# VectorE multiplies the messages before it builds the next gather's selection matrix

## The chip, the cores and the metric

The kernel runs on one core of a Trainium2 chip. The core has five engines that run their own instruction streams and meet only at semaphores: TensorE (PE in the profile, its weight loads PEld), VectorE (DVE), ScalarE (ACT), GpSimd (POOL) and SyncE (SP, which here only issues transfers). The metric is the device time of one execution in microseconds (us); lower is better. The kernel before has a median of 2307.05 us over three runs (2303.33 to 2308.21).

## The reference

The work is one layer of a graph network on 6,250 nodes with 256 channels and 100,000 edges. The part that matters here is the message passing over the edges:

```
filt = silu(rbf @ Wf1 + bf1) @ Wf2 + bf2        # per edge, 20 -> 256 -> 256
msg  = x[col] * filt                            # col = dst, the edges are sorted by it
agg  = segment_sum(msg, row)                    # row = src, in no order
h    = silu(agg @ Wu1 + bu1) @ Wu2 + bu2        # then a batch norm over the nodes
```

A linear attention with a gate ("mix") is computed from the same normalized rows, the two are added to x, and a slice attention ("ffn") follows. These later parts are not touched.

## The kernel before

The program has six stages, one after the other, each a block with a barrier at its end: `opening`, `messages_and_attention`, `update_nodes`, `slice_tokens`, `slice_attention`, `slice_output`. The change is in the second one, which runs from about 227 us to 1782 us.

**The tiling.** The edges are cut into 98 chunks of 1,024, and a chunk into four pairs (`PAIRS`), each of two tiles of 128 edges: 392 pairs. The loop runs over pairs. A pass (`group`) is 14 chunks, so 56 pairs; the first and the last pass are written out in straight code, the five between them are one hardware loop. Every engine runs the same loop over pairs in its own order. Index c is a chunk, j a pair in it, p the parity of c.

**What happens to a pair.** These are the names that the rows show:
- `spread` (`indicate`, L1159, VectorE): a 0/1 matrix that says which of 128 nodes in a window each edge wants. Two buffers, by j % 2.
- `gather` (L967, TensorE): two matmuls of `window` with `spread` as weights; they pick the node rows for each edge.
- `copy_rows` (L1096, ScalarE): out of PSUM into `gathered`.
- `hidden` (L957, TensorE), `silu` (L1070, ScalarE): the first layer of the edge filter, once per pair.
- `filt` (L977 and L979, TensorE): the second layer, six matmuls (ten in the trace), into one of two PSUM banks.
- `message` (L1195, VectorE): `msg` = filter times gathered rows. It waits for `filt`, `copy_rows` and, two pairs back, `merge`.
- `high_half` (L1089, ScalarE), `low_half` (L1164, VectorE): the message split into a rounded part and its rest.
- `equal` (L1174, VectorE): `same`, the 0/1 matrix of edges with equal source.
- `merge` (L991, TensorE): four matmuls that sum messages with equal source inside a tile; `copy_sums` (L1078, ScalarE) brings them to `summed`.
- `out_rows` (L1184 `redirect`, L1187 `out_idx`, VectorE): the target rows.
- `scatter` (L924, GpSimd): two indirect DMAs per pair that add the sums to one of four tables in HBM. A scatter waits until the one before it into the same table has landed. `copy_sums` of a chunk waits for the scatters of two chunks earlier, so the engines can be at most two chunks, 16 scatters, ahead of GpSimd. The first five chunks use two tables only.

**The order on the engines.** It is written out by hand. In slot j TensorE does gather(j+1), filt(j), a `hidden`, merge(j-1) and then a bit of the mix part. ScalarE does copy_rows(j+1), every second slot the rounding of the edge attributes (L1085), silu, high_half(j), copy_sums(j-1). VectorE does spread(j+2), message(j), same, low_half(j), every second slot the rest of the attributes (L1150), out_rows(j-1), and its bit of the mix part. So TensorE's gather in slot j+1 reads the `spread` that VectorE wrote in slot j.

**The mix part** is laid along the same loop (`output(s, place)`, 56 places in a pass). At 14 of the places TensorE has extra matmuls: 2 for the gate's hidden layer (L1026), 4 for the gate (L1034), 4 for the query (L1041), 4 for the projection (L1050 and L1052). VectorE has its own extra work at places near them (L1222, L1231, L1240, L1248).

Of the kernel before, what the change touches and what calls it, by code (L numbers as in the profile page):

```python
# [689 lines left out]
def is_first(v):  # L690
    return isinstance(v, int) and v == 0
# [21 lines left out]
def messages_and_attention(nc, sem, sb, g):  # L713
# [87 lines left out]
    with nc.Block() as block:  # L801
# [342 lines left out]
        def _(dve):  # L1144
            V = nc.vector

            def low_attr(c, h):

                dve.wait_ge(attr_rounded, 2 * c + h + 1)
                V.tensor_tensor(attr_parts[64:SPAN, h, :], attr[64:SPAN, h, :],  # L1150
                                attr_parts[64:SPAN, h, :].bitcast(F32), ALU.subtract).then_inc(attr_ready, 1)

            def indicate(c, j):

                if j % 2 == 0:
                    dve.wait_ge(drow_in[j // 2], 16 * (c + 1))
                if not (is_first(c) and j < 2):
                    dve.wait_ge(gath_made, PAIRS * c + j - 1)
                V.tensor_scalar(spread[:, j % 2, :], dst_row[:, j // 2, ds(j % 2 * PC, PC)],  # L1159
                                g.window_row[:, ds(PAIRS * c + j, 1)], None, ALU.is_equal).then_inc(spread_ready, 1)  # L1160

            def low_half(c, j):
                dve.wait_ge(high_ready, PAIRS * c + j + 1)
                V.tensor_tensor(msg_low[:, j % 2, :, 0:C], msg[:, j % 2, :, :], msg_high[:, j % 2, :, 0:C].bitcast(F32),  # L1164
                                ALU.subtract).then_inc(low_ready, 1)

            def equal(i, p, j):

                c = 2 * i + p
                if j == 0:  # L1170
                    dve.wait_ge(row_in[p], 16 * i + 16)
                if not is_first(i):
                    dve.wait_ge(sum_made, PAIRS * (c - 2) + j + 1)
                V.tensor_tensor(same[:, p, 2 * j:2 * j + 2, :], src_row[:, p, ds(j * PC, PC)].rearrange("p (t n) -> p t n", n=P),  # L1174
                                g.src_f[:, ds(c * ET + 2 * j, 2)].unsqueeze(2).to_broadcast([P, 2, P]),
                                ALU.is_equal).then_inc(same_ready, 1)

            def out_rows(c, p, j):

                dve.wait_ge(sum_ready, PAIRS * c + j + 1)
                here = ds(c * ET + 2 * j, 2)
                V.scalar_tensor_tensor(out=redirect[:, j % 2, :], in0=summed[p][:, ds(2 * j, 2), C], scalar=g.first_limit[:, 0:1],  # L1184
                                       in1=g.to_trash[:, here], op0=ALU.is_gt, op1=ALU.mult).then_inc(redirected, 1)
                dve.wait_ge(redirected, PAIRS * c + j + 1)
                V.tensor_tensor(out_idx[:, here], redirect[:, j % 2, :], g.src_f[:, here], ALU.add).then_inc(out_ready, 1)  # L1187

            def message(c, j):
                dve.wait_ge(gath_copied, PAIRS * c + j + 1)  # L1190
                dve.wait_ge(late_in[j], 32 * (c + 1))
                dve.wait_ge(filt_made, PAIRS * c + j + 1)
                if not (is_first(c) and j < 2):
                    dve.wait_ge(sum_made, PAIRS * c + j - 1)
                V.tensor_tensor(msg[:, j % 2, :, :], fps[j % 2][:].rearrange("p (t c) -> p t c", c=C),  # L1195
                                gathered[:, j, :, :], ALU.mult).then_inc(msg_ready, 1)

            def chunk(i, p, last, work):
                c = 2 * i + p
                for j in range(PAIRS):  # L1200
                    if j < 2:
                        indicate(c, j + 2)
                    elif not last:
                        indicate(c + 1, j - 2)
                    message(c, j)
                    if not last:
                        equal(i + p, 1 - p, j)
                    low_half(c, j)
                    if not last and j % 2 == 0:
                        low_attr(c + 1, j // 2)  # L1210
                    if j:
                        out_rows(c, p, j - 1)
                    elif not is_first(c):
                        out_rows(c - 1, 1 - p, PAIRS - 1)
                    work(j)
# [47 lines left out]
            for j in range(PAIRS):  # L1263
                equal(0, 0, j)
            along(dve, chunk, output)
            out_rows(NCH - 1, 1, PAIRS - 1)

# [935 lines left out]
```

## Time and profile before

| what | value |
|---|---|
| median of three runs | 2307.05 us (2303.33 to 2308.21) |
| the profiled execution | 2303.33 us |
| its span, first to last instruction | 2301.6 us |
| mean granted TensorE clock | 0.945 of full speed |
| TensorE busy (weight loads) | 1950.2 us, 85% (1587.6 us, 69%) |
| VectorE busy | 1602.5 us, 70% |
| ScalarE busy | 1353.8 us, 59% |
| GpSimd busy | 1462.0 us, 64% |
| GpSimd's scatters (L924), 784 | 1257.3 us busy, 314.1 us idle just before them |
| low_half (L1164), 392 | 272.6 us busy, 173.8 us idle before, for ScalarE's high half |
| message (L1195), 392 | 267.5 us busy, 64.4 us idle before, 59.7 of it for `filt` |

The busy shares are means over six stages with different limits; for this change only the stage from 227 us to 1782 us counts. Idle time of an engine is put down to whatever released it last. A row of the timeline gives the start in us, the duration in us, the engine and line, what is written and read, how many instructions were merged in the row, and in brackets the idle time of the engine before it. The ends of matmuls are modelled.

### The profile page before, as it was taken

How to read it: one execution, taken by the hardware profiler on the slowest of the kernel's cores; microseconds unless marked ns; L12 is line 12 of the kernel's file. 1: busy time of each engine (PE TensorE's matmuls, PEld its weight loads, DVE VectorE, ACT ScalarE, POOL GpSimd, SP SyncE). 2: the span in 40 equal slices, each digit the busy share in tenths (PEclk: the TensorE clock that was granted, in tenths of full speed). 3: DMA queues.
4: the chain of work that ended last, by engine and by line, in shares of the span. 5: the costliest groups of instructions: out<-in, count | busy, mean ns of one | idle time of the engine just before them, and what ended most of it. 6: DMA issues, size and time to landing. Idle time of an engine off the chain costs nothing. (4 is left out here: it accounts for less than half of the span.)

```text
span 2301.6 us, 41285 instructions
## 1 busy us (share of the span) xinstructions
PE 1950.2 (85%) x10226; PEld 1587.6 (69%) x10226; DVE 1602.5 (70%) x3624; ACT 1353.8 (59%) x2428; POOL 1462.0 (64%) x991
## 2 busy tenths in 40 slices
PE   1777879989989998899889889988994486899878
PEld 1545657767877777687777777776773365688668
DVE  4663656768767877777787768777773467899745
ACT  0433656667767766776677677667762364466423
POOL 1120457888888888888888888888888460355400
PEclk9888999999999999999999999999997796899979
DMA  6435978888889888998988898898887881000002
GB/s 184 182 138 192 296 165 141 153 177 162 159 161 174 162 152 176 164 163 150 187 159 160 150 186 159 155 164 166 160 153 100 246 287 45 1 0 0 20 19 94
DMA packets 306126, 337.33 MB, mean 147 GB/s; under 512 B 35430, under 2 KB 269399, under 8 KB 305808
## 3 DMA queue, kind: packets, MB, share of 16 engines
q0 software_dynamic: 112896, 102.81, 36.2%
q1 hardware_dynamic: 187088, 227.31, 32.9%
q10 hardware_dynamic: 5888, 4.40, 0.8%
q8 instruction: 89, 1.46, 0.3%
q14 instruction: 165, 1.35, 0.2%
HBM read 179.32 MB, written 155.07 MB: 145 GB/s over the span
## 5 line engine op out<-in xcount | busy, mean ns | idle before, releaser
L924 POOL DMA_INDIRECT sums<-summed,out_idx x784 | 1257.3, 1604 | 314.1 <-issue 203.0
L979 PE MATMUL bank<-wf,hidT 128*128 128x256 f32 x3136 | 801.7, 384 | 0.0
L979 PEld LDWEIGHTS bank<-wf,hidT 128*128 128x128 f32 x3136 | 547.0, 192 | 54.7
L1070 ACT ACTIVATE hidT<-bank,bf 128x512 f32<-128x512 f32 x392 | 269.7, 688 | 232.3 <-PE bank L957 225.6
L1164 DVE TENSOR_TENSOR msg_low<-msg,msg_high 128x512 fp32r<-128x512 f32 x392 | 272.6, 695 | 173.8 <-ACT msg_high L1089 173.8
L1195 DVE TENSOR_TENSOR msg<-bank,gathered 128x512 f32<-128x512 f32 x392 | 267.5, 682 | 64.4 <-PE bank L979 59.7
L1089 ACT ACTIVATE msg_high<-msg 128x512 fp32r<-128x512 f32 x392 | 247.4, 631 | 110.1 <-DVE msg L1195 105.5
L977 PE MATMUL bank<-gnn_bf_halves,ones 128*128 128x256 f32 x784 | 298.0, 380 | 0.0
L1078 ACT ACTIVATE summed<-pair 128x516 f32<-128x516 f32 x392 | 230.7, 589 | 101.2 <-DMA sums<-summed,out_idx 100.6
L967 PE MATMUL bank<-window,spread 128*128 128x256 f32 x784 | 197.4, 333 | 75.4 <-DVE spread L1159 45.7
L1096 ACT ACTIVATE gathered<-bank 128x512 f32<-128x512 f32 x392 | 231.9, 592 | 36.5 <-PE bank L967 28.5
L957 PE MATMUL bank<-attr_parts,wf_parts 84*128 84x512 f32 x392 | 222.7, 568 | 34.1 <-DVE attr_parts L1150 28.3
L991 PE MATMUL pair<-msg_high,same 128*128 128x258 f32 x784 | 211.3, 291 | 36.7 <-ACT summed L1078 28.6
L967 PEld LDWEIGHTS bank<-window,spread 128*128 128x128 f32 x784 | 124.5, 191 | 149.0 <-issue 101.4
L991 PE MATMUL pair<-msg_low,same 128*128 128x258 f32 x784 | 204.9, 282 | 0.0
L1159 DVE TENSOR_SCALAR spread<-dst_row,window_row 128x256 fp32r<-128x256 int16 x392 | 161.1, 411 | 56.3 <-issue 28.0
L991 PEld LDWEIGHTS pair<-msg_high,same 128*128 128x128 f32 x784 | 150.2, 192 | 61.4 <-issue 40.0
L1174 DVE TENSOR_TENSOR same<-src_row,src_f 128x256 fp32r<-128x256 int16 x392 | 161.7, 413 | 0.0
L991 PEld LDWEIGHTS pair<-msg_low,same 128*128 128x128 f32 x784 | 150.1, 191 | 14.8
L977 PEld LDWEIGHTS bank<-gnn_bf_halves,ones 128*128 128x128 f32 x784 | 150.8, 192 | 10.8
L1150 DVE TENSOR_TENSOR attr_parts<-attr,attr_parts 20x512 fp32r<-20x512 f32 x196 | 134.3, 685 | 11.5 <-ACT attr_parts L1085 5.3
L1184 DVE SCALAR_TENSOR_TENSOR redirect<-summed,first_limit,to_trash 128x2 f32<-128x2 f32 x392 | 86.1, 220 | 70.4 <-ACT summed L1078 65.0
(327 smaller groups left out, 2899.1 us busy)
## 6 DMA issues: line engine op xcount, KB each, us to landing
window<-xn_halves SPq DMA_DIRECT2D x392, 128.0 KB
sums<-gate SPq DMA_DIRECT2D x32, 800.0 KB, 7.9
src_row<-id_rows SPq DMA_DIRECT2D x98, 256.0 KB, 4.4
dst_row<-id_rows SPq DMA_DIRECT2D x196, 128.0 KB, 4.6
part<-sums SPq DMA_DIRECT2D x48, 512.0 KB, 6.0
attr<-attr_T SPq DMA_DIRECT2D x588, 40.0 KB
xn_halves<-xn_halves SPq DMA_DIRECT2D x7, 1792.0 KB, 6.5
sums<-summed,out_idx POOLq DMA_INDIRECT x784
```

What stands on the lines that cost most here:

```text
L924: nc.gpsimd.indirect_dma_start(g.sums_dram[k], bass.IndirectOffsetOnAxis(ap=out_idx[:, ET * c + t:ET * c + t + 1], axis=0), summed[c % 2][ ...
L957: T.matmul(hps[:], g.wf1_parts[:, ds(f * P, P)], attr_parts[:, h, :], start=True, stop=True).then_inc(hid_made, 1)
L967: mm = T.matmul(gps[:, ds(t * C, C)], spread[:, j % 2, ds(t * P, P)], window[:, j, :], start=True, stop=True)
L977: T.matmul(out, g.ones2[:], g.bf2[:], start=True, stop=False)
L979: mm = T.matmul(out, hidT[:, j // 2, f, ds((2 * (j % 2) + t) * P, P)], g.wf2[:, f, :], start=False, stop=f == CB - 1)
L991: mm = T.matmul(sps[:, t, 0:XW], same[:, p, 2 * j + t, :], half[:, j % 2, t, :], start=k == 0, stop=k == 1)
L1070: A.activation(hidT[:, h, f, :], hps[:], ACT.Silu, bias=g.bf1[:, f:f + 1]).then_inc(hid_ready, 1)
L1078: A.activation(summed[p][:, ds(2 * j, 2), :], sps[:, :, 0:XW], ACT.Copy).then_inc(sum_ready, 1)
L1089: A.activation(msg_high[:, j % 2, :, 0:C], msg[:, j % 2, :, :], ACT.Copy).then_inc(high_ready, 1)
L1096: A.activation(gathered[:, j, :, :], gps[:].rearrange("p (t c) -> p t c", c=C), ACT.Copy).then_inc(gath_copied, 1)
L1164: V.tensor_tensor(msg_low[:, j % 2, :, 0:C], msg[:, j % 2, :, :], msg_high[:, j % 2, :, 0:C].bitcast(F32), ALU.subtract).then_inc(low_read ...
L1195: V.tensor_tensor(msg[:, j % 2, :, :], fps[j % 2][:].rearrange("p (t c) -> p t c", c=C), gathered[:, j, :, :], ALU.mult).then_inc(msg_read ...
```

## The change

In VectorE's loop over pairs, `message` now stands ahead of `indicate` (which builds `spread`). Nothing is added or removed.

```diff
             def chunk(i, p, last, work):
                 c = 2 * i + p
                 for j in range(PAIRS):
+                    message(c, j)
                     if j < 2:
                         indicate(c, j + 2)
                     elif not last:
                         indicate(c + 1, j - 2)
-                    message(c, j)
                     if not last:
                         equal(i + p, 1 - p, j)
                     low_half(c, j)
```

On VectorE, in the first chunk, slots j = 2 and j = 3, before. `e_filt_made` is counted up by `filt`, `e_gath_made` by `gather`, `e_high_ready` by ScalarE's high half, `e_sum_ready` by `copy_sums`, `e_drow_in0` by the load of the chunk's destinations:

```order
L1159 TENSOR_SCALAR spread<-dst_row,window_row 128x256 [waits e_gath_made,e_drow_in0]
L1195 TENSOR_TENSOR msg<-bank,gathered 128x512 [waits e_filt_made,e_sum_made,e_late_in2,e_gath_copied]
L1174 TENSOR_TENSOR same<-src_row,src_f 128x256
L1164 TENSOR_TENSOR msg_low<-msg,msg_high 128x2x256 [waits e_high_ready]
L1150 TENSOR_TENSOR attr_parts<-attr,attr_parts 20x512 [waits e_attr_rounded]
L1184 SCALAR_TENSOR_TENSOR redirect<-summed,first_limit,to_trash 128x2 [waits e_sum_ready]
L1187 TENSOR_TENSOR out_idx<-redirect,src_f 128x2 [waits e_redirected]
L1159 TENSOR_SCALAR spread<-dst_row,window_row 128x256 [waits e_gath_made]
```

The same place in the changed kernel:

```order
L1195 TENSOR_TENSOR msg<-bank,gathered 128x512 [waits e_filt_made,e_sum_made,e_late_in2,e_gath_copied]
L1159 TENSOR_SCALAR spread<-dst_row,window_row 128x256 [waits e_gath_made,e_drow_in0]
L1174 TENSOR_TENSOR same<-src_row,src_f 128x256
L1164 TENSOR_TENSOR msg_low<-msg,msg_high 128x2x256 [waits e_high_ready]
L1150 TENSOR_TENSOR attr_parts<-attr,attr_parts 20x512 [waits e_attr_rounded]
L1184 SCALAR_TENSOR_TENSOR redirect<-summed,first_limit,to_trash 128x2 [waits e_sum_ready]
L1187 TENSOR_TENSOR out_idx<-redirect,src_f 128x2 [waits e_redirected]
L1195 TENSOR_TENSOR msg<-bank,gathered 128x512 [waits e_filt_made,e_sum_made,e_late_in3,e_gath_copied]
```

`spread` has moved behind an instruction that waits for `filt` of the same slot. TensorE's order is the same in both kernels. One slot of it, from one gather to the next (the first line's `e_spread_ready` is counted up by L1159):

```order
L967 MATMUL bank<-window,spread 128x256 [waits e_gath_copied,e_window_in0,e_spread_ready]
L967 MATMUL bank<-window,spread 128x256
L977 MATMUL bank<-gnn_bf_halves,ones 128x256 [waits e_msg_ready,e_hid_ready]
L979 MATMUL bank<-wf,hidT 128x256 x2
L977 MATMUL bank<-gnn_bf_halves,ones 128x256
L979 MATMUL bank<-wf,hidT 128x256 x2
L957 MATMUL bank<-attr_parts,wf_parts 128x512 [waits e_hid_ready,e_attr_ready]
L991 MATMUL pair<-msg_high,same 128x258 [waits e_sum_ready,e_same_ready,e_low_ready]
L991 MATMUL pair<-msg_low,same 128x258
L991 MATMUL pair<-msg_high,same 128x258
L991 MATMUL pair<-msg_low,same 128x258
L967 MATMUL bank<-window,spread 128x256 [waits e_gath_copied,e_window_in1,e_spread_ready]
```

Nothing moves here; the gather at the end of the piece stands behind the `spread` of the slot that the piece shows.

## Rows read from the trace of the kernel before

**Rows 1.** Waits of the whole span: engine, line, releaser, us, times, longest.
```profile
DVE msg_low L1164 <- ACT msg_high L1089: 173.8, 392, 2.4
...
POOL sums L924 <- DVE out_idx L1187: 34.6, 19, 23.0
...
PE bank L967 <- DVE spread L1159: 45.7, 78, 1.6
```

**Rows 2.** Groups by line: count, busy us, mean ns, idle before.
```profile
L924 POOL DMA_INDIRECT sums<-summed,out_idx x784 | 1257.3, 1604 | 314.1 <-issue 203.0
```

**Rows 3.** Windows, messages (L1195) only: stretch, us, busy (count), clock, DMA share, GB/s.
```profile
462.30:683.60 221.30, 38.18 (x56) 0.98 0.88 162
683.60:1329.50 645.90, 114.59 (x168) 0.99 0.90 164
1329.50:1540.30 210.80, 38.16 (x56) 1.00 0.90 164
1540.30:1750.00 209.70, 37.63 (x56) 0.99 0.89 161
```

**Rows 4.** Timeline of one slot, 909.8 to 913.5 us.
```profile
909.86 0.55 DVE L1159 TENSOR_SCALAR spread<-dst_row,window_row 128x256 fp32r<-128x256 int16 x1
...
910.33 0.67 DVE L1195 TENSOR_TENSOR msg<-bank,gathered 128x512 f32<-128x512 f32 x1
...
910.46 0.50 PE L967 MATMUL bank<-window,spread 128*128 128x256 f32 x2
...
910.92 0.41 DVE L1174 TENSOR_TENSOR same<-src_row,src_f 128x256 fp32r<-128x256 int16 x1
...
911.90 1.02 PE L979 MATMUL bank<-wf,hidT 128*128 128x256 f32 x4
...
912.88 0.35 DVE L1159 TENSOR_SCALAR spread<-dst_row,window_row 128x256 fp32r<-128x256 int16 x1
...
913.14 0.68 DVE L1195 TENSOR_TENSOR msg<-bank,gathered 128x512 f32<-128x512 f32 x1
...
913.48 0.40 PE L967 MATMUL bank<-window,spread 128*128 128x256 f32 x2
```

**Rows 5.** Groups by line: `spread`, the attributes' rest, and the mix part's scaling.
```profile
L1159 DVE TENSOR_SCALAR spread<-dst_row,window_row 128x256 fp32r<-128x256 int16 x392 | 161.1, 411 | 56.3 <-issue 28.0 <-DVE res_stage L1248 9.6 <-DMA dst_row<-id_rows 9.2
L1150 DVE TENSOR_TENSOR attr_parts<-attr,attr_parts 20x512 fp32r<-20x512 f32 x196 | 134.3, 685 | 11.5 <-ACT attr_parts L1085 5.3
...
L1231 DVE TENSOR_SCALAR res_stage<-res_stage,sum_scale,sum_shift 128x256 f32<-128x256 f32 x49 | 21.6, 476 | 0.0
```

**Rows 6.** Timeline of TensorE, gathers around a query and a projection slot.
```profile
992.83 0.40 PE L967 MATMUL bank<-window,spread 128*128 128x256 f32 x2
996.89 0.63 PE L967 MATMUL bank<-window,spread 128*128 128x256 f32 x1
...
1076.55 0.50 PE L967 MATMUL bank<-window,spread 128*128 128x256 f32 x2 [0.96 <-DVE spread L1159]
...
1081.34 0.58 PE L967 MATMUL bank<-window,spread 128*128 128x256 f32 x2
```

**Rows 7.** Timeline around the jump back to the loop's start.
```profile
1103.17 0.47 PE L967 MATMUL bank<-window,spread 128*128 128x256 f32 x2
...
1110.56 0.49 PE L967 MATMUL bank<-window,spread 128*128 128x256 f32 x2 [3.83 <-issue]
...
1114.75 0.69 DVE L1195 TENSOR_TENSOR msg<-bank,gathered 128x512 f32<-128x512 f32 x1 [1.58 <-PE bank L979]
...
1115.25 0.40 PE L967 MATMUL bank<-window,spread 128*128 128x256 f32 x2
```

**Rows 8.** Timeline of the stage's end, on ScalarE, VectorE and GpSimd.
```profile
1754.57 0.60 ACT L1078 ACTIVATE summed<-pair 128x516 f32<-128x516 f32 x1 [2.77 <-DMA sums<-summed,out_idx]
...
1755.46 0.16 DVE L1187 TENSOR_TENSOR out_idx<-redirect,src_f 128x2 int32<-128x2 f32 x1
...
1780.32 1.55 POOL L924 DMA_INDIRECT sums<-summed,out_idx  x1 [0.30 <-issue]
```

## The prediction

> **What bounds the kernel now.** I read the waits first, then the groups by line, then windows, then a few slots of the timeline. The stage in question runs from the first message at 227.5 us to the last scatter. Its slowest engine is GpSimd. A scatter lasts 1604 ns on average [rows 2] and the next follows 0.30 us later even when nothing holds it [rows 8], so a pair needs 2 x (1.60 + 0.30) = 3.81 us, and a pass of 56 pairs 213 us. The messages, made on VectorE, come at 645.9 / 3 = 215.3 us per pass in the loop's middle [rows 3]: the others keep step with GpSimd, they don't pass it. How far they are ahead is seen at the end: the last `out_idx` starts at 1755.46 us, the last scatter ends at 1780.32 + 1.55 = 1781.87 us [rows 8], 26.4 us later, though that pair's own two scatters take 3.8. ScalarE's last copy of sums had even waited 2.77 us for a scatter to land [rows 8]. GpSimd waited for an `out_idx` only 34.6 us in all, 23.0 of them once, at the start [rows 1].
>
> Two things follow. Making VectorE or TensorE faster can gain little. Making them slower is free only up to a point: they have to lose more than GpSimd's slack and the lead of some 22 us before it shows, and from there every us counts.
>
> **What the change does on VectorE.** 392 times `low_half` waited for ScalarE's high half, 173.8 us in all [rows 1], 0.44 us each. Only `same` stood between message and `low_half`. Now `spread` stands there too: it costs 0.41 us on average [rows 5], so it fills that hole, and a slot of VectorE becomes up to 0.4 us shorter. Read from VectorE alone the change is a gain of 392 x 0.41 = 161 us of VectorE time.
>
> **What it does to TensorE.** `spread` for pair j+2 now stands behind message(j), and message(j) waits for filt(j). TensorE's next instruction group, gather(j+2), needs that `spread`, and filt(j+1) is queued behind the gather. That closes a ring which before didn't exist: gather, filt, message, spread, gather. Its length is the least time a slot can take:
> - from the gather's start to the end of filt: 910.46 to 911.90 + 1.02 = 912.92, 2.46 us [rows 4]
> - from there to the message's start at 913.14: 0.22 us [rows 4]
> - from the message's start to the next VectorE instruction's start: 910.33 to 910.92, 0.59 us [rows 4]
> - `spread` itself: 0.35 us at 912.88, 0.55 at 909.86 [rows 4], on average 0.41 [rows 5]; I take the average
> - from the end of `spread` (909.86 + 0.55 = 910.41) to the gather at 910.46: 0.05 us [rows 4]
>
> The sum is 3.73 us. A slot in which nothing held TensorE took 910.46 to 913.48, 3.02 us [rows 4]. Within the ring, `hidden` and merge run on TensorE while VectorE works on message and `spread`; they are hidden, and about 0.7 us of TensorE's time is lost per slot. In 78 slots TensorE waited for `spread` already, 45.7 us in all [rows 1], because VectorE was late; that wait is now there nearly always.
>
> Does anything in VectorE's slot exceed 3.73? From message to message it was 913.14 - 910.33 = 2.81 us in a slot without attributes [rows 4]; with them it is 0.69 more [rows 5], 3.5, and both included the wait that now goes. So only slots with extra mix work exceed: of the four with the scaling, 2 x 0.476 = 0.95 us more [rows 5], the two with attributes, by 0.7 us each, 1.4 us per pass.
>
> **The sum over a pass.** Of 56 slots:
> - 14 have extra matmuls on TensorE. They stand after merge, where TensorE would otherwise wait for `spread`. A query slot took 996.89 - 992.83 = 4.06 us, a projection slot 1081.34 - 1076.55 = 4.79 us [rows 6]. Both are over 3.73 and so stay. With eight (gate, query) at 4.06 and six (projection, hidden) at 4.79: 61.2 us.
> - 2 lie around the jump to the loop's start: 1103.17 to 1115.25, 12.08 us. There filt is slow, and the message came at 1114.75; the gather after it now comes at 1114.75 + 0.59 + 0.41 + 0.05 = 1115.80. So 12.6 us [rows 7].
> - 40 at 3.73: 149.2 us.
> - VectorE's excess: 1.4 us.
>
> Together 224.4 us against 215.3 now, 9.1 us more. TensorE and VectorE become slower than GpSimd's 213, and so the bound.
>
> **The sum over the stage.** The first pass I leave: its start is set by scatters into two tables, and its later slots already came no faster than the new ring lets them, held back by GpSimd. Four passes with a jump: 4 x 9.1 = 36.4. The sixth has no jump back: 224.4 - (12.6 - 2 x 3.73) = 219.3 against 210.8 [rows 3], 8.5. The last has one interval less, 215.6 against 209.7 [rows 3], 5.9. In all the last message comes 50.8 us later. The first of these passes uses up much of the lead. Once it is gone, GpSimd ends 0.16 + 0.30 + 1.84 + 1.55 = 3.85 us after the last `out_idx` starts instead of 26.4: 22.6 us come back. The last copy of sums no longer waits its 2.77 us [rows 8]. 50.8 - 22.6 - 2.8 = 25.4 us. After the stage nothing changes.
>
> The profiled execution took 2303.33 us (span 2301.6) and becomes 2328.7. It was the fastest of three; against the median of 2307.05 the forecast is 2332.5 us, 1.1% slower. I round up to 2334, since extra mix work other than the scaling was put at nothing.
>
> **What else is moved.** SyncE's load of destinations waits for `spread` instructions which now come up to 0.6 us later in their slot; the rows are used two slots on, over 7 us, and VectorE waited for that load 9.2 us in all [rows 5], so I put it at nothing. ScalarE gets its message no later than before. The two buffers of `spread` wait for a gather two slots back, long done.
>
> **A rule of the skill on the third term.** The row has the instruction behind a message start 0.59 us after it while the message lasts 0.67 [rows 4], so they overlap by 0.08. The Trainium skill, "VectorE: DVE Perf Modes", section "The DRAIN you can't avoid", says that the next operation does not start until the pipeline has emptied, though one that isn't held may start earlier. By the strict form the ring would be 3.81 and the time 0.08 x 240 = 19 us more; the trace does not agree with it for these two instructions.
>
> **Rivals.**
> - *GpSimd stays the bound.* VectorE's slot really is shorter, TensorE gets `spread` early enough, and the slots average what they do now. The place is the ring, the price is nought, at most a gain of the 34.6 - 23.0 = 11.6 us that GpSimd waited for `out_idx` [rows 1]: 2295 to 2307. For it: VectorE was the last to be waited for in the slots with a wait for `spread`. Against it: the ring's 2.46 + 0.22 us are read before either VectorE term. It decides at the point where the 25.4 us are gone: 25.4 / 6 / 40 = 0.11 us, a ring of 3.62 or less. With `spread` at its shortest, 0.35, the ring is 3.67: still 11 us slower. Also here belongs that the change doesn't do what it says, since messages seldom waited for `spread` alone. Chance 0.14, of which 0.05 for a gain over 0.2%.
> - *Every spread pays more.* Behind a message `spread` starts only when that has ended (+0.08), or it always falls into the bad phase (0.55 instead of 0.41). 240 slots of 3.73 make 19 to 34 us: 2353 to 2368. For it: both lengths are in the rows. Chance 0.21.
> - *The clock falls more often.* TensorE idles in every slot now. After the jump's idle 3.83 us its clock fell, and from gather to message took 1114.75 - 1110.56 = 4.19 us instead of 2.68 [rows 4, 7]. If ten slots of each of six passes ran so: 60 x 1.5 = 90 us, 2424. Against it: idle times of 0.96 us left the next slots at full speed [rows 6], and the passes show 0.98 to 1.00 [rows 3]. Chance 0.07.
>
> **Chances and range.** The forecast has 0.58; its own range is 2318 to 2350, from `spread` at 0.35 to one in which it costs 0.07 more. A difference under 0.2% (4.6 us) can't be told from none. Faster 0.05; same 0.12, from the first rival and the forecast's lower tail; slower 0.83. The range 2308 to 2368 reaches into the first rival and takes in the second.
>
> **What would show it.** In the profile after: TensorE waiting for `spread` in most slots, 0.6 to 0.7 us each, some 170 us in all; the wait of `msg_low` for ScalarE near zero; messages waiting for filt instead; 224 us per pass; the last scatter 4 to 6 us behind the last `out_idx` instead of 26; GpSimd waiting for `out_idx`. If GpSimd's end is still 20 us behind, the first rival holds, and if `spread` behind a message starts later than 0.59 us, the second.

## The result, and the profile after

The changed kernel takes 2348.86 us (median of four, 2346.89 to 2350.79) against 2307.63 us (median of four, with one more run of the kernel before): ratio 1.0182, 95% interval 1.0165 to 1.0200. It is 41 us slower. The forecast was 2334 us, slower, with a range up to 2368. The sign and the mechanism came out; the size was 27 us forecast and 41 measured, and the part on the prediction says where the rest went.

The groups by line of the kernel after (line, engine, what, count, busy us, mean ns, idle before it and what ended it):

```profile
L1195 DVE TENSOR_TENSOR msg<-bank,gathered 128x512 f32<-128x512 f32 x392 | 270.8, 691 | 346.7 <-PE bank L979 292.9 <-issue 38.9 <-DVE res_stage L1248 6.4
...
L967 PE MATMUL bank<-window,spread 128*128 128x256 f32 x784 | 207.0, 346 | 199.3 <-DVE spread L1159 100.0 <-issue 71.1 <-DVE msg L1195 25.3
...
L1164 DVE TENSOR_TENSOR msg_low<-msg,msg_high 128x512 fp32r<-128x512 f32 x392 | 271.3, 692 | 52.5 <-ACT msg_high L1089 23.7 <-issue 1.9
...
L1159 DVE TENSOR_SCALAR spread<-dst_row,window_row 128x256 fp32r<-128x256 int16 x392 | 158.7, 405 | 0.0
```

VectorE's wait for ScalarE's high half fell from 173.8 us [rows 1] to 23.7: the good half of the change did what it does. In its place VectorE waits for `filt` before the message, 292.9 us where it was 59.7, and TensorE idles 199.3 us before its gathers, where it was 75.4:

```profile
L967 PE MATMUL bank<-window,spread 128*128 128x256 f32 x784 | 197.4, 333 | 75.4 <-DVE spread L1159 45.7
```

Of the 199.3 only 100.0 are put down to `spread`. In the kernel with the wait for `spread` moved last (below), whose time is the same, it is 189.0 of 204.1. All of VectorE's gain, and more, is spent waiting in the ring.

One slot without any other hold, after (timeline: start us, duration us, engine, line; brackets are idle time before):

```profile
987.58 0.50 PE L967 MATMUL bank<-window,spread 128*128 128x256 f32 x2 [0.81 <-DVE spread L1159]
...
990.25 0.69 DVE L1195 TENSOR_TENSOR msg<-bank,gathered 128x512 f32<-128x512 f32 x1 [0.89 <-PE bank L979]
990.86 0.34 DVE L1159 TENSOR_SCALAR spread<-dst_row,window_row 128x256 fp32r<-128x256 int16 x1
...
991.26 0.50 PE L967 MATMUL bank<-window,spread 128*128 128x256 f32 x2 [0.49 <-issue]
```

From gather to message 2.67 us (forecast 2.68), message to `spread` 0.61 (0.59), `spread` 0.34 (0.41 on average), to the next gather 0.06 (0.05): 3.68 us. Compare [rows 4], where the slot took 3.02 because the `spread` it needed stood ahead of the message.

The windows after, messages only, the same passes as in [rows 3] (stretch, us, busy and count, granted clock, DMA share, GB/s); the first row is the pass that [rows 3] doesn't show:

```profile
229.60:470.40 240.80, 38.67 (x56) 0.98 0.85 185
470.40:698.30 227.90, 38.70 (x56) 0.99 0.89 159
698.30:1381.00 682.70, 116.10 (x168) 0.99 0.87 156
1381.00:1604.00 223.00, 38.70 (x56) 1.00 0.87 156
1604.00:1820.60 216.60, 38.01 (x56) 1.00 0.87 155
```

A looped pass takes 682.7 / 3 = 227.6 us instead of 215.3. The clock is no lower than before, which settles that rival. And the lead over GpSimd is gone: it waited 84.8 us for an `out_idx`, where it was 34.6 [rows 1].

```profile
POOL sums L924 <- DVE out_idx L1187: 84.8, 59, 23.0
```

The end of the stage after:

```profile
1824.38 0.16 DVE L1187 TENSOR_TENSOR out_idx<-redirect,src_f 128x2 int32<-128x2 f32 x1
1825.62 1.54 POOL L924 DMA_INDIRECT sums<-summed,out_idx  x1 [0.30 <-issue]
...
1831.16 1.55 POOL L924 DMA_INDIRECT sums<-summed,out_idx  x1 [0.30 <-issue]
```

The last scatter ends 1832.71 - 1824.38 = 8.3 us behind the start of the last `out_idx`, where it was 26.4 [rows 8].

### The profile page after: what moved, and what is told of

The parts are those of the page before. It is cut to its first block and busy times, and to the rows that moved or that the text cites. A ratio compares the mean times of both kernels' runs of the same rounds, so it can differ in the third digit from the quotient of the medians.

```text
span 2348.7 us, 41320 instructions
## 1 busy us (share of the span) xinstructions
PE 1940.6 (83%) x10226; PEld 1598.6 (68%) x10226; DVE 1596.6 (68%) x3624; ACT 1355.0 (58%) x2428; POOL 1462.8 (62%) x991
## 5 line engine op out<-in xcount | busy, mean ns | idle before, releaser
L1195 DVE TENSOR_TENSOR msg<-bank,gathered 128x512 f32<-128x512 f32 x392 | 270.8, 691 | 346.7 <-PE bank L979 292.9
L967 PE MATMUL bank<-window,spread 128*128 128x256 f32 x784 | 207.0, 346 | 199.3 <-DVE spread L1159 100.0
L1164 DVE TENSOR_TENSOR msg_low<-msg,msg_high 128x512 fp32r<-128x512 f32 x392 | 271.3, 692 | 52.5 <-ACT msg_high L1089 23.7
L957 PE MATMUL bank<-attr_parts,wf_parts 84*128 84x512 f32 x392 | 231.9, 592 | 10.2 <-DVE attr_parts L1150 8.1
L1159 DVE TENSOR_SCALAR spread<-dst_row,window_row 128x256 fp32r<-128x256 int16 x392 | 158.7, 405 | 0.0
L1085 ACT ACTIVATE attr_parts<-attr 84x512 fp32r<-84x512 f32 x196 | 122.0, 623 | 16.2 <-DMA attr<-attr_T 16.1
```

The lines of the kernel that those rows point to most:

```text
L957: T.matmul(hps[:], g.wf1_parts[:, ds(f * P, P)], attr_parts[:, h, :], start=True, stop=True).then_inc(hid_made, 1)
L967: mm = T.matmul(gps[:, ds(t * C, C)], spread[:, j % 2, ds(t * P, P)], window[:, j, :], start=True, stop=True)
```

## The experiments

There are eleven kernels. Each ratio is to runs of the kernel before on the same chip, whose medians were 2310.72, 2308.12 and 2308.43 us.

### Opening the ring: four buffers for spread

The message stays first, but `spread` is built three pairs ahead instead of two, so the gather of the next slot no longer needs the one behind this slot's message.

```diff
-    spread = sb("spread", [P, 2, PC], F32R)
+    spread = sb("spread", [P, PAIRS, PC], F32R)
...
-                if not (is_first(c) and j < 2):
-                    dve.wait_ge(gath_made, PAIRS * c + j - 1)
-                V.tensor_scalar(spread[:, j % 2, :],
+                if not is_first(c):
+                    dve.wait_ge(gath_made, PAIRS * c + j - 3)
+                V.tensor_scalar(spread[:, j, :],
...
                     message(c, j)
-                    if j < 2:
-                        indicate(c, j + 2)
+                    if j < 1:
+                        indicate(c, j + 3)
                     elif not last:
-                        indicate(c + 1, j - 2)
+                        indicate(c + 1, j - 1)
```

(SyncE also issues each load of the destinations one slot earlier, and three `spread` are built before the loop.)

> The changed kernel with four buffers for spread instead of two, and spread built three pairs ahead instead of two, still behind the message; the loads of the destinations are issued one slot earlier. VectorE's order and work are the changed kernel's, but the ring gather, filt, message, spread, gather is opened by one slot. Ring theory: the whole loss goes, GpSimd is the bound again, 2295 to 2312 us (ratio to before 0.995 to 1.002), and TensorE hardly waits for spread. Rival, that a spread behind a message is bad in itself (VectorE's pipeline, the port shared with GpSimd, later highs and sums): it stays at 2335 to 2355 us.

Measured: 2299.65 us, ratio to before 0.9956 (0.9941 to 0.9970). The whole loss is gone. Its waits (engine, line, releaser, us, times, longest; the lines are shifted by 2):

```profile
ACT summed L1080 <- DMA sums<-summed,out_idx: 214.5, 155, 5.1
...
DVE msg L1197 <- PE bank L981: 111.8, 109, 7.7
...
DVE msg_low L1166 <- ACT msg_high L1091: 45.9, 63, 2.3
```

The wait for the high half stays short with the message first; TensorE waits for `spread` only 6.6 us in all. ScalarE now waits 214.5 us for scatters of two chunks before: the compute engines push against GpSimd. A `spread` behind the message isn't bad in itself.

### The same ring in the old order

VectorE keeps the order of the kernel before. TensorE's gather also waits for the `same` that stands behind the message, which no data needs.

```diff
                 for j in range(PAIRS):
+                    if not (is_first(c) and j == 0) and (j == 0 or not last):
+                        pe.wait_ge(same_ready, PAIRS * (c + 1) + j)
                     if j < PAIRS - 1:
                         gather(c, j + 1)
```

> The kernel before, its order of VectorE untouched (spread, message, same), with one more wait on TensorE: the gather of slot j+1 also waits for the same that VectorE makes in slot j behind the message. Nothing of the data needs it. It puts a ring of the same length into the old order: 2.67 to the message, 0.60, 0.41, 0.05, 3.73 us, with 0 to 0.25 us for one more register instruction. Ring theory: as slow as the changed kernel or slower, 2340 to 2385 us. Rival, that the cost lies in where spread stands or in VectorE's order: 2300 to 2312 us as before.

Measured: 2378.92 us, ratio 1.0296 (1.0275 to 1.0317). Two of its waits (lines of TensorE as before, those of VectorE shifted by 2), and its three middle passes:

```profile
PE bank L967 <- DVE same L1176: 217.1, 282, 1.8
...
DVE msg_low L1166 <- ACT msg_high L1091: 165.8, 392, 2.1
...
704.70:1402.20 697.50, 115.83 (x168) 0.99 0.86 152
```

With `spread` early, VectorE's order untouched and its old wait for the high half (165.8 us) in place, a dependence alone costs 2378.92 - 2310.72 = 68 us. So the loss is the dependence's, not the order's.

### The ring made longer

```diff
                     message(c, j)
+                    if not last:
+                        equal(i + p, 1 - p, j)
                     if j < 2:
                         indicate(c, j + 2)
                     elif not last:
                         indicate(c + 1, j - 2)
-                    if not last:
-                        equal(i + p, 1 - p, j)
```

> The changed kernel with spread one instruction later still, behind same. The ring gets longer by same's 0.27 us from start to start plus what two instructions less overlapped cost, 0.3 to 0.4 us. Ring theory: 45 of 56 slots lengthen, 7 passes, 0.3 to 0.4 us each: 95 to 125 us more than the changed kernel, 2445 to 2475 us. Rival, that only VectorE's total work and GpSimd count: no change against the changed kernel, 2349 us, since the same instructions are there.

Measured: 2414.81 us, ratio 1.0454 (1.0432 to 1.0476). The ratio is 0.027 above the changed kernel's, some 63 us: longer ring, more time, but less than I expected. Timeline of one slot, and the middle passes:

```profile
1011.29 0.69 DVE L1195 TENSOR_TENSOR msg<-bank,gathered 128x512 f32<-128x512 f32 x1 [0.59 <-PE bank L979]
1011.90 0.41 DVE L1174 TENSOR_TENSOR same<-src_row,src_f 128x256 fp32r<-128x256 int16 x1
1012.23 0.35 DVE L1159 TENSOR_SCALAR spread<-dst_row,window_row 128x256 fp32r<-128x256 int16 x1
...
717.30:1427.40 710.10, 116.22 (x168) 0.99 0.84 149
```

`spread` starts 0.94 us behind the message instead of 0.61. I had expected 45 slots to lengthen by 0.3 to 0.4 us. But over the three middle passes `spread` itself lasts 0.355 us on average instead of 0.410, so the ring grew by only 0.28, and the pass by 236.7 - 227.6 = 9.1 us, which is 33 slots' worth. A ring of 4.0 still hides under the query and gate slots of 4.06 us [rows 6], and under slots that VectorE had made long already.

### Half of the slots

Message first only for even j (slots that also have the attributes' rest), or only for odd j.

```diff
+                    if j % 2 == 0:
+                        message(c, j)
                     if j < 2:
                         indicate(c, j + 2)
                     elif not last:
                         indicate(c + 1, j - 2)
-                    message(c, j)
+                    if j % 2 != 0:
+                        message(c, j)
```

(For the odd kernel the 0s are 1s.)

> The message first only in slots with even j, those in which VectorE also has the attributes' rest; in odd slots spread stays first. In the kernel before the even slots took about 3.7 to 3.8 us when VectorE set the pace, the odd ones 3.0 to 3.1. The ring's 3.68 to 3.74 is no longer than an even slot was. Ring theory: next to nothing, ratio to before 0.997 to 1.003. A theory in which each message-first slot costs the same: half of the changed kernel's loss, 2328 us.

> The message first only in slots with odd j. They took 3.0 to 3.1 us and get the ring's 3.68 to 3.74; the even ones keep 3.7 to 3.8. Ring theory: nearly the whole loss or a little more, 2335 to 2355 us. A theory in which each message-first slot costs the same: half of it, 2328 us.

Measured: even 2303.12 us, ratio 0.9977 (0.9965 to 0.9990); odd 2348.23 us, ratio 1.0185 (1.0156 to 1.0213). The odd half alone costs as much as the whole change, the even half nothing. (The four runs of the odd kernel spread from 2338.93 to 2357.15 us.) The three middle passes, first of even, then of odd:

```profile
693.70:1340.40 646.70, 115.70 (x168) 0.99 0.90 164
```
```profile
700.80:1375.80 675.00, 115.99 (x168) 0.99 0.89 157
```

215.6 and 225.0 us per pass. How long such slots are when GpSimd doesn't hold them is seen in the kernel before with half of its scatters (next section; lines shifted by 3). From message to message an even slot took 884.27 - 880.66 = 3.61 us there, and the odd one behind it 887.11 - 884.27 = 2.84:

```profile
880.66 0.69 DVE L1198 TENSOR_TENSOR msg<-bank,gathered 128x512 f32<-128x512 f32 x1
...
884.27 0.69 DVE L1198 TENSOR_TENSOR msg<-bank,gathered 128x512 f32<-128x512 f32 x1
...
887.11 0.68 DVE L1198 TENSOR_TENSOR msg<-bank,gathered 128x512 f32<-128x512 f32 x1
```

A ring of 3.68 adds almost nothing to the first and 0.8 us to the second. A ring has a length, not a cost: it costs only where the slot was shorter than it. The even kernel alone would not show this, since GpSimd hides some 50 us (next section), about half of the 91. The odd kernel does: with half of the 91 it would have lost next to nothing too, and it lost all 41.

### Without half of the scatters

Of each pair only the first tile's sums are added to the tables; the second tile's scatter is left out, and GpSimd only counts the semaphore up.

```diff
+                    if t % 2:
+                        pool.sem_inc(added[k], 16)
+                        continue
                     nc.gpsimd.indirect_dma_start(
```

This was put into the kernel before, the changed one, the one with four buffers, and one with four buffers in the old order.

> The kernel before with every second scatter left out: of each pair only the first tile's sums are added to the tables, for the other GpSimd only counts the semaphore up. GpSimd needs 1.9 us per pair instead of 3.8 and is no longer the bound. This shows the pace of TensorE, VectorE and ScalarE by themselves. If GpSimd was the bound only just, as I read it: 209 to 214 us per looped pass, the lead of 22 us at the end is gone, the time 2255 to 2285 us. If the compute engines were the bound all along: only the end's 20 us go and the passes stay at 215.

> The changed kernel with the same scatters left out. Ring theory: its looped passes stay at 225 to 228 us, since GpSimd has nothing to do with them, and the time at 2335 to 2350 us, so that the change costs 70 us or more of compute, of which GpSimd's slack hid some 25 to 40. If spread behind the message is stretched by GpSimd's scatters (0.45 to 0.67 us instead of 0.34 in a quarter of the slots), that stretching halves too: 3.3 us per pass go to about 1.7, 10 us less. Rival, that the changed kernel is slow because GpSimd is: it falls as much as the kernel before.

> The message first with four buffers for spread, built three pairs ahead (the ring open), and every second scatter left out, so that GpSimd isn't the bound. With the scatters in, this kernel took 2299.65 us, and ScalarE waited 214.5 us for scatters of two chunks before, so its compute engines are faster than can be seen there. If the message-first order saves VectorE its wait for the high half, and VectorE sets the pace: 0.36 us less in some 40 of 56 slots, 197 to 205 us per looped pass against 212, and 2170 to 2205 us against the 2232.76 of the kernel before without these scatters. If TensorE sets the pace instead, at 3.0 to 3.1 us per slot and 61 us for the 14 with extra work: also near 200. If the order is worth nothing: 209 to 213 us per pass and 2220 to 2235 us.

> The same with every second scatter left out. TensorE no longer waits for spread (45.7 us in the kernel before), but VectorE, which I take for the one that sets the pace there, does the same work in the same order. So 208 to 212 us per looped pass and 2215 to 2235 us, and the difference to the message-first kernel with four buffers and the same scatters left out is the worth of the order by itself. If the buffers alone give the gain: about 200 us per pass.

Measured, with the same kernels with all scatters beside them:

| kernel | all scatters | half of them | looped pass, half |
|---|---|---|---|
| before | 2307.6 | 2232.76 | 211.0 |
| changed | 2348.86 | 2323.46 | 225.0 |
| four buffers, message first | 2299.65 | 2195.66 | 205.2 |
| four buffers, old order | 2305.78 | 2227.60 | 210.5 |

The rows of the last column, one for each kernel in that order (messages of three looped passes, to be divided by three):

```profile
662.10:1295.10 633.00, 115.34 (x168) 0.98 0.64 132
```
```profile
684.20:1359.30 675.10, 116.19 (x168) 1.00 0.61 124
```
```profile
661.30:1277.00 615.70, 116.07 (x168) 0.99 0.67 136
```
```profile
664.80:1296.40 631.60, 115.38 (x168) 0.98 0.65 133
```

Three readings. First, without GpSimd's hold the change costs 2323.46 - 2232.76 = 91 us; with it, 41. GpSimd had been hiding 50. Second, with the ring open the message-first order is worth 2227.60 - 2195.66 = 32 us by itself; the 5 us between the two kernels in the old order (ratios 0.9649, 0.9623 to 0.9675, and 0.9677, 0.9663 to 0.9691) can't be told from none. The idea behind the edit is sound, its place in the dependences isn't. Third, the kernel before fell further than I expected (2232.76 against 2255 to 2285): the looped passes came as forecast, but the first and the two last ones, which GpSimd had held too, sped up more: 221.6, 205.7 and 195.9 us. The changed kernel was missed by 12 us on the same side, and for the same reason in its first pass, 228.9 us instead of 240.8:

```profile
229.40:458.30 228.90, 38.73 (x56) 0.99 0.70 168
```

The mean of `spread` also fell, from 405 ns to 362 (the line is shifted by 3). Some 40 ns in each of the 40 slots that the ring paces are 1.7 us per pass, of the 227.6 - 225.0 = 2.6 that a looped pass lost:

```profile
L1162 DVE TENSOR_SCALAR spread<-dst_row,window_row 128x256 fp32r<-128x256 int16 x392 | 141.7, 362 | 0.0
```

### The gap between spread and gather

In the timeline after, 16 to 18 of the 56 gathers in a looped pass start 0.22 to 0.25 us behind the end of `spread`, not 0.05. (The expectation below says 21.) One of them:

```profile
982.87 0.51 DVE L1159 TENSOR_SCALAR spread<-dst_row,window_row 128x256 fp32r<-128x256 int16 x1
983.62 0.47 PE L967 MATMUL bank<-window,spread 128*128 128x256 f32 x2 [0.85 <-issue]
```

TensorE's program has, in 21 places of the loop, the wait for `spread` on a register instruction, and one more instruction behind it before the weights are loaded (105 in five passes; where such a gather shows no long gap, TensorE itself was late):

```profile
L963 PEldq FUSED_REGOPS  x105: 37/37/42, 467.6 to 1597.5; - x105
```

I put that wait last:

```diff
-                pe.wait_ge(spread_ready, PAIRS * c + j + 1)
                 pe.wait_ge(window_in[j], 16 * (c + 1))
                 if not (is_first(c) and j == 0):
                     pe.wait_ge(gath_copied, PAIRS * c + j)
+                pe.wait_ge(spread_ready, PAIRS * c + j + 1)
```

> The changed kernel with TensorE's three waits before a gather in another order, the one for spread last. In the changed kernel 21 of 56 gathers in a looped pass start 0.25 us behind the end of spread instead of 0.05, all of them where a register instruction stands between that wait and the matmul. If that is what makes the gap: 21 x 0.2 = 4.2 us per looped pass, five passes, 21 us less, 2328 us (ratio to before 1.009), and the gaps of 0.25 are gone. If the gap comes from a transfer or from another wait: no change, 2349 us.

Measured: 2350.82 us, ratio 1.0185 (1.0166 to 1.0203): no gain, where 21 us were expected. Timeline of one gather, and the middle passes:

```profile
989.81 0.51 DVE L1159 TENSOR_SCALAR spread<-dst_row,window_row 128x256 fp32r<-128x256 int16 x1
990.46 0.47 PE L967 MATMUL bank<-window,spread 128*128 128x256 f32 x2 [0.75 <-DVE spread L1159]
...
697.60:1378.80 681.20, 116.11 (x168) 0.99 0.88 156
```

Here the gap is 990.46 - 990.32 = 0.14 us. Counted over a looped pass, the gaps from 0.20 to 0.30 fell from 17 or more to 3, but 23 or more were now between 0.14 and 0.16, where the changed kernel has none, and in the last pass 40 were. The trace's records say what carries the wait for `spread`. In the changed kernel it is the weight load itself where the gap is 0.05 or 0.06 (215 gathers) and a register instruction with one more behind it where it is 0.22 to 0.25 (87). In this kernel it is a semaphore instruction right ahead of the weight load where the gap is 0.14 or 0.15 (197), and the weight load where it is 0.05 or 0.06 (96). So the long gaps do belong to the order of the waits, as supposed, but the new order gave most of the short ones a semaphore instruction. Over the 40 slots that the ring paces in a looped pass the mean gap only fell from 0.12 to 0.10 us, and `spread` was longer by as much (0.42 instead of 0.41). Why `spread` was longer is open.

### The buffers without the order

The kernel with four buffers, with `indicate` ahead of `message` again.

> The kernel before's order (spread first) with four buffers and spread built three pairs ahead. It tells what of the 0.4% of the message-first kernel with four buffers is the buffers'. GpSimd is the bound in both. If the gain comes from the message standing first: ratio 0.998 to 1.002. If it comes from spread being early, or from the loads being issued in another order: 0.994 to 0.998.

Measured: 2305.78 us, ratio 0.9981 (0.9967 to 0.9996). Against 0.9956 (0.9941 to 0.9970) with the message first. The intervals just touch; with GpSimd as the bound the order is worth some 0.2%, and that much can't be called shown. The kernel with four buffers and the message first has the lowest median of those with all scatters, and is faster than both the kernel before and the changed one.

## Why the prediction held, and where it was off

**The bound.** Right, and more so than stated. GpSimd was the bound and the compute engines had their own slack: 211.0 us per looped pass without its hold, against 215.3 with it. I had put the slack of the other passes at next to nothing; the half-scatter runs show some 14 us in the last.

**The ring.** Right. 3.68 us measured in a clean slot, 3.73 forecast with the average `spread`; that it is the cause is shown by opening it (loss gone), by putting it into the old order (loss there) and by lengthening it.

**Only slots shorter than the ring pay.** Right, and the even and odd kernels show it best.

**The overlap behind a message.** The row after has the same overlap as before: `spread` starts 990.86 - 990.25 = 0.61 us behind a message that lasts 0.69. That rival's first half is out. The strict form in the Trainium skill, "VectorE: DVE Perf Modes", section "The DRAIN you can't avoid", that the next operation doesn't start until the pipeline has emptied, would have it at 0.69 or later. The trace agrees with what the section adds, that a next operation which isn't held starts earlier.

**The rival of a dearer spread.** Its mean was 405 ns against 411 before, so it wasn't dearer. Its length goes with where it falls beside a scatter: the 129 that began 0.4 to 0.8 us after the start of one lasted 0.52 us on average, the other 263 lasted 0.35. With half of the scatters the mean was 362 ns; in the kernel with `spread` behind `same`, which has all scatters, only 29 fell in that stretch and the mean was 361. The Trainium skill, "SBUF — State Buffer", section "SBUF: two separate sides", says of the ports that VectorE and GpSimd share that for an operation which needs them the loser blocks for the other's whole instruction; here no `spread` was held for a scatter's 1.54 us, the longest was 0.68. No run shows whether `spread` or a scatter uses those ports.

**The sum: 27 us forecast, 41 measured.** In the profiles the last scatter ended at 1832.71 us, forecast 1807.3. These terms of the sum were mis-sized:
- *A looped pass*, 224.4 against 227.6: 9.5 us over the three in the middle. The step that missed most is the ring's last term, "from the end of `spread` to the gather", which I read off one slot as 0.05. Over the 40 slots that the ring paces its mean was 0.12, which makes 2.7 us per pass. Both gaps were in the trace before, in slots where TensorE waited for `spread`; one row was not enough. The first term was 2.50 on average instead of 2.46 (1.4 us per pass), the third 0.61 instead of 0.59 (0.7). Against them, the two slots around the jump took 11.7 us instead of 12.6, and the 14 with extra matmuls 60.7 instead of 61.2.
- *The second pass* was given the loop's 9.1 us, though it took 221.3 already [rows 3], so that by the prediction's own 224.4 only 3.1 were due. This slip put 6.0 us too much into the sum, and made the forecast look closer than its terms were: without it, it is 2328 us.
- *VectorE's excess*, 1.4 us, was put on the wrong slots. Six slots of a looped pass cost some 2.3 us so, among them the one behind the gate's hidden layer (timeline after). But four others came 0.1 us sooner than the second term's 0.22, and the term and the excess together came out as forecast (10.0 to 10.3 us against 10.2). Behind the hidden layer `low_half` waits 1.13 us for ScalarE, which loads two tables of 1.28 us each ahead of it, and L1222 stands behind it, so the message comes 966.40 - 962.97 = 3.43 us behind its gather:

```profile
962.97 0.51 PE L967 MATMUL bank<-window,spread 128*128 128x256 f32 x2 [0.49 <-DVE spread L1159]
...
964.38 0.69 DVE L1164 TENSOR_TENSOR msg_low<-msg,msg_high 128x512 fp32r<-128x512 f32 x1 [1.13 <-ACT msg_high L1089]
...
965.46 0.62 DVE L1222 TENSOR_TENSOR hid<-bank,r_rows 64x448 f32<-64x448 f32 x1
966.40 0.69 DVE L1195 TENSOR_TENSOR msg<-bank,gathered 128x512 f32<-128x512 f32 x1 [0.33 <-PE pair L991]
```

- *The first pass*, "I leave": it went from 234.9 (462.30 - 227.40, the starts of the first messages of the first two passes) to 240.8, and the stage began 2.2 us later, which isn't the change's. The second took 227.9, 2.5 less than the 230.4 that the sum implies, the sixth 223.0 and the last 216.6, 3.7 and 1.0 more than forecast.
- *The end*: 8.3 us from the last `out_idx` to the last scatter's end, not 3.85, since the last pairs come faster than GpSimd takes them; and 1.1 us more from message to `out_idx`.
- *After the stage* 3.7 us less passed than before, not nothing. The cause is open.

## What to carry to other kernels

Before an instruction is moved behind one that waits, follow its result round: if another engine needs it before it can make what is being waited for, the move closes a ring across engines, and the ring's length is a floor for every iteration, however much idle time the move fills. A ring costs only in iterations shorter than it, so where iterations alternate, an order can pay in one kind and not in the other. One more buffer and one more step of lead open the ring and keep the gain; how much of either shows depends on the engine that is the bound, here GpSimd, which hid 50 of 91 us.

## What was not expected of the hardware

A gather that waits for `spread` starts 0.05 us behind its end where the weight load itself carries the wait, 0.14 us where a semaphore instruction right ahead of the load carries it, and 0.22 to 0.25 us where a register instruction does, with one more instruction before the load; a ring pays this in each turn. `spread` lasts 0.34 us, and in the changed kernel up to 0.68 when it begins 0.4 to 0.8 us after the start of one of GpSimd's scatters; with half of these its mean fell from 405 to 362 ns.
